# The output bias as a row of the folded values, in place of a one-row matmul

## The edit

`bo` is no longer added by TensorE. It is sent from memory once, straight into partition 96 of the tenth group of `vo_sb`, and column 9 x 128 + 96 = 1248 of `E` is the one that holds ones. The tenth group of `vo_sb` is set to zero once, ahead of that transfer, and ScalarE's eviction of the group in each turn writes its 80 real rows alone. The one-row matmul and its operands `bo_row` and `bo_place` are gone; SyncE waits for the zeros before it sends `bo`.

```diff
--- before.py
+++ after.py
@@ -61,7 +61,7 @@
     SEG_START = [0, 3, 6]
     CHUNKS = [(0, 4), (4, 4), (8, NKT - 8)]
     EPS = 1e-5
-    CONSTS = 11
+    CONSTS = 9
     MAGIC = 12582912.0
     HALF = S // 2
     TAIL_SLOTS = 3
@@ -88,6 +88,7 @@
     ROUND_AT = 11
     VO_ACT = 12
     NV = 3
+    ONE_AT = 96
     NX = 5
 
     x_v = x.rearrange("b (t p) d -> b p t d", p=P)
@@ -141,8 +142,6 @@
         vecs = sb("vecs", [P, 4 * NJ])
         bk8 = sb("bk8", [P, NJ])
         cw = sb("cw", [P, NF, 3])
-        bo_row = sb("bo_row", [1, D])
-        bo_place = sb("bo_place", [1, P])
         row_bc = sb("row_bc", [P, 2 * D + 2])
         gates = sb("gates", [1, 2])
         carrier = sb("carrier", [1, NT])
@@ -405,7 +404,8 @@
                     sp.wait_ge(x_in, 16)
                 sp.dma_start(X[:, 0, rows_h, :], x_v[0, :, rows_h, :]).then_inc(x_in, 16)
             sp.dma_start(wo_sb[:, :, :], wo.rearrange("(j p) n -> p j n", p=P)).then_inc(wo_in, 16)
-            rows = ((bo_row[:, :], bo), (row_in[:, 0:D], ln_gamma), (row_in[:, D:2 * D], ln_beta),
+            sp.wait_ge(const_step, 3)
+            rows = ((vo_sb[ONE_AT:ONE_AT + 1, NKT - 1, :], bo), (row_in[:, 0:D], ln_gamma), (row_in[:, D:2 * D], ln_beta),
                     (row_in[:, 2 * D:2 * D + 1], g_xattn), (row_in[:, 2 * D + 1:2 * D + 2], g_ffn))
             for dst, v in rows:
                 sp.dma_start(dst, v.rearrange("(o d) -> o d", o=1)).then_inc(row_sem, 16)
@@ -454,12 +454,12 @@
                                pattern=[[-1, P]], channel_multiplier=1).then_inc(consts, 1)
             pool.memset(v_blk[:, :, :], 0.0).then_inc(consts, 1)
 
-            pool.memset(E[:, :, HK:HK + 1], 1.0).then_inc(consts, 1)
             pool.memset(xn[:, :, 0:1], 1.0).then_inc(consts, 1)
-            pool.memset(E[:, :, HK + 1:NKT * P], 0.0).then_inc(consts, 1)
-            pool.memset(bo_place[:, :], 0.0).then_inc(const_step, 1)
-            pool.wait_ge(const_step, 2)
-            pool.memset(bo_place[:, HK % P:HK % P + 1], 1.0).then_inc(consts, 1)
+            pool.memset(E[:, :, HK:NKT * P], 0.0).then_inc(const_step, 1)
+            pool.memset(vo_sb[:, NKT - 1, :], 0.0).then_inc(const_step, 1)
+            pool.wait_ge(const_step, 3)
+            one = (NKT - 1) * P + ONE_AT
+            pool.memset(E[:, :, one:one + 1], 1.0).then_inc(consts, 1)
             pool.wait_ge(consts, CONSTS)
 
 
@@ -662,7 +662,9 @@
 
                     wait(act, fold_filled, b, n, NFOLD)
                     if n >= VO_ACT:
-                        nc.scalar.activation(vo_sb[:, FOLDS[n][1], :], fold_bank(n)[:, 0:D], ACT.Copy).then_inc(vo_act, 1)
+                        rows = min(P, HK - FOLDS[n][1] * P)
+                        nc.scalar.activation(vo_sb[0:rows, FOLDS[n][1], :], fold_bank(n)[0:rows, 0:D], ACT.Copy)\
+                            .then_inc(vo_act, 1)
                     for j in range(NV, NJ):
                         if NQ + tiles_of(j - NV)[-1] == n:
                             value_block(j)
@@ -1337,9 +1339,7 @@
                         for j in js:
                             at = P + i * P - j * PAIR
                             last = nc.tensor.matmul(bank[:, 0:D], v_blk[:, j % NV, at:at + P], wo_sb[:, j, :],
-                                                    start=(j == js[0]), stop=(j == js[-1] and i < NKT - 1))
-                        if i == NKT - 1:
-                            last = nc.tensor.matmul(bank[:, 0:D], bo_place[:, :], bo_row[:, :], start=False, stop=True)
+                                                    start=(j == js[0]), stop=(j == js[-1]))
                         last.then_inc(fold_filled, 1)
                     if feed:
                         u_transposed(1)
```

## The program it belongs to

```python
scores = einsum('bqhd,bkhd->bhqk', q, k) / TEMP
attn = softmax(scores, axis=-1)
out = einsum('bhqk,bkhd->bqhd', attn, v).reshape(b, sq, N_HEAD * VALUE_DIM)
out = out @ Wo + bo + residual          # x: (4, 1024, 256), context: (4, 77, 256)
mu, var = mean(out), var(out)
return (out - mu) * rsqrt(var + EPS) * ln_gamma + ln_beta
...
x = x + tanh(g_xattn[0]) * xattn(layernorm(x), ctx, ctx, ...)
x = x + tanh(g_ffn[0]) * ffn(layernorm(x), w1, conv_w, conv_b, w2)
```

## The kernel as it stood

| | |
|---|---|
| median of 3 runs | 676.07 us (675.39 to 679.15) |
| profiled execution | 677.32 us, span 675.4 us |
| busy | PE 538.1 (80%), DVE 478.3 (71%), ACT 421.4 (62%), POOL 313.1 (46%) |
| chain that ended last | issue 32%, POOL 24%, PE 19%, DVE 16%, ACT 7% |
| granted TensorE clock, mean | 0.886 |

### One profiled run, no edit

The page is one execution under the profiler, slowest core; times in us unless marked ns, Lnnn a source line. Parts: engine busy times, 40 slices in busy tenths (PEclk is TensorE's granted clock), DMA queues, the critical chain, the costliest instruction groups (busy, mean ns, idle before and its releaser), DMA issues.

```text
span 675.4 us, 9923 instructions
## 1 busy us (share of the span) xinstructions
PE 538.1 (80%) x2671; PEld 445.3 (66%) x2671; DVE 478.3 (71%) x1028; ACT 421.4 (62%) x1498; POOL 313.1 (46%) x351
## 2 busy tenths in 40 slices
PE   4978987977899977876999976668999779647245
PEld 3666876866688865755788866556888658435123
DVE  1274577436578879857678788975678798758967
ACT  1356664656798842766798943558888636558314
POOL 2022447361347853752268843933367825830021
PEclk9979998997999977966999987888999988769667
DMA  7500000011000000120000000030000000010001
GB/s 271 184 2 1 0 2 0 2 57 37 1 1 0 1 1 0 33 95 32 0 0 0 0 0 32 0 126 1 0 0 1 0 0 1 11 52 0 0 0 63
DMA packets 14682, 17.10 MB, mean 25 GB/s; under 512 B 1490, under 2 KB 13609, under 8 KB 14633
## 3 DMA queue, kind: packets, MB, share of 16 engines
q1 hardware_dynamic: 14633, 16.60, 7.2%
HBM read 12.41 MB, written 4.19 MB: 25 GB/s over the span
## 4 chain that ended last, share of the span: by engine, by line
issue 32%; POOL 24%; PE 19%; DVE 16%; ACT 7%; DMA 1%; POOLq 1%; SPq 0%; DVEq 0%; ACTq 0%
POOL E L515 8%; PE pO L1394 4%; POOL zmax L501 4%; ACT E L675 4%; PE pS L1385 3%; POOL y L528 2%; POOL y L526 2%; POOL y_rstd L519 2%; DVE zmax L1070 2%; DVE Z L1091 2%; PE pH L1421 1%; POOL Z L493 1%; DVE Z L1052 1%; DVE Z L1044 1%; POOL X L531 1%
## 5 line engine op out<-in xcount | busy, mean ns | idle before, releaser
L675 ACT ACTIVATE E<-pS,smax 128x77 f32<-128x77 f32 x512 | 159.5, 370 | 37.1 <-DVE smax L980 37.0
L515 POOL TENSOR_TENSOR E<-E,srec 128x462 f32<-128x462 f32 (+1 forms) x96 | 87.8, 920 | 157.9 <-DVE srec L986 157.7
L1394 PE MATMUL pO<-vo_sb,pT_sb 128*128 128x256 f32 x640 | 145.3, 379 | 0.0
L1394 PEld LDWEIGHTS pO<-vo_sb,pT_sb 128*128 128x128 f32 x640 | 119.7, 190 | 15.3
L675 ACT ACTIVATION_READ_ACCUMULATOR E<-pS,smax 128x1 f32 x512 | 128.7, 252 | 0.0
L619 ACT ACTIVATE pT_sb<-pT 128x512 f32<-128x512 f32 (+1 forms) x96 | 50.3, 534 | 68.9 <-PE pT L1371 68.2
L1385 PE MATMUL pS<-qk_hi,xT_hi 128*128 128x462 f32 (+1 forms) x192 | 79.5, 417 | 3.4 <-DVE xT_lo L920 3.4
L980 DVE TENSOR_REDUCE smax<-pS 128x6 f32<-128x462 f32 (+1 forms) x96 | 55.5, 582 | 33.5 <-PE pS L1385 33.4
L1385 PE MATMUL pS<-qk_lo,xT_hi 128*128 128x462 f32 (+1 forms) x192 | 73.2, 385 | 0.0
L1371 PE MATMUL pT<-ident,E 128*128 128x128 f32 x320 | 54.3, 296 | 18.5 <-POOL E L515 17.5
L1371 PEld LDWEIGHTS pT<-ident,E 128*128 128x128 f32 x320 | 40.8, 151 | 32.4 <-POOL E L515 20.0
(11 more groups left out here) (196 smaller groups left out, 1102.5 us busy)
## 6 DMA issues: line engine op xcount, KB each, us to landing
X<-in_x SPq DMA_DIRECT2D x8, 512.0 KB, 3.5
out<-X SPq DMA_DIRECT2D x8, 512.0 KB, 2.9
E<-in_x SPq DMA_DIRECT2D x3, 512.0 KB, 4.5
Z<-in_L_xattn_Wk SPq DMA_DIRECT2D x1, 1024.0 KB, 5.8
Z<-in_L_xattn_Wv SPq DMA_DIRECT2D x1, 1024.0 KB, 6.6
Z<-in_L_xattn_Wq SPq DMA_DIRECT2D x1, 1024.0 KB, 8.8
wo_sb<-in_L_xattn_Wo SPq DMA_DIRECT2D x1, 1024.0 KB, 6.5
Z<-in_L_ffn_w SPq DMA_DIRECT2D x1, 1024.0 KB, 7.3
```

The source lines that it names most:

```text
L515: pool.tensor_tensor(e, e, r, ALU.mult).then_inc(probs_ready, 1)
L675: last = nc.scalar.activation(E[:, t % 2, h * NK:(h + 1) * NK], pS[:, g, at:at + NK], ACT.Exp, bias=smax[:, t % 2, h:h + 1], accum_out=ssu ...
L1394: last = nc.tensor.matmul(pO[:, 0:D], pT_sb[:, k0 + k, :], vo_sb[:, k0 + k, :], start=(k0 + k == 0), stop=(k0 + k == NKT - 1))
```

## A guess before measuring

The prediction took TensorE to bound the kernel where the change acts. From 676.07 us it took 2.5 us for the removed passes, giving 673.6, then allowed a little for later waits: 673.8 us, range 671.8 to 676.3.

## Measured

The kernel now needs 0.57% less time.

| | before | after |
|---|---|---|
| median of 19 runs each | 676.5 us | 673.2 us |
| ratio after to before | | 0.9943 (0.9926 to 0.9960) |
| span of the profiled execution | 675.4 us | 671.3 us |
| mean granted clock there | 0.886 | 0.890 |

A forecast was written before the change was run, and what follows sets the result against it.

The forecast's parts named there:

- That TensorE is on the path there, with no slack behind it: Value folds to transposes of the hidden input, turn 1: TensorE runs without wait, ScalarE and VectorE wait behind it; 0.63 us.
- 0.63 us in each loop turn and 0.6 us in turn 0, 2.5 us in all: One-row bias matmul: removing its two passes saves 3 x 0.63 us in the loop and an estimated 0.6 us in turn 0.
- That the eviction keeps its time, and that memsets and SyncE's wait cost nothing: Eviction over 80 partitions stays 0.38 us; at the start, memset ends near 4.3 us, before TensorE's 8.05 and SyncE's 14.1 us.
- That later waits may take some of the 2.5 us back, for 673.8 us and a change within 0.5%: Waits behind the removed matmul may lose a little, moving 673.6 to 673.8 us; chance of within 0.5% 0.81.
- That a granted clock lower by 0.01 could turn the sign, to 676.3 us: Matmuls of all four turns: denser work lowers the clock, 1% of 124 us each, 5 us, half on the path.

## Looking back

### Why the prediction was right, and its gain too small

**The cause.** The change makes the kernel faster because TensorE no longer runs a one-row matmul, two passes in each of four turns, between the value folds and the transposes that ScalarE, and VectorE behind it, wait for. With that matmul alone taken out of the kernel before it took 0.9958 of the time (0.9935 to 0.9981); with a one-row matmul of zeros put back into the changed kernel it took 0.9991 (0.9964 to 1.0019), no difference from before. The changed kernel took 0.9943 (0.9926 to 0.9960) of the time of before, and 0.9945 (0.9919 to 0.9972) in a second series.

**That TensorE is on the path there, with no slack behind it: right.** From the last pair of fold passes to the next transposes turn 1 took 1.15 us and takes 0.52 us; ScalarE's copy behind them moved with it, and VectorE's wait for that copy fell from 5.31 to 4.64 us.

**0.63 us in each loop turn and 0.6 us in turn 0, 2.5 us in all: right.** The two traces show 0.63 or 0.64 us in each of the four turns, 2.5 us. The size of it isn't what the passes take: in the experiment with four more one-row matmuls eight passes added 1.73 us, 0.22 us each, so two are worth 0.43 us, as two fold passes took between others of their kind. The other 0.2 us goes with pauses of the weight load: it stood idle for 0.33 us ahead of the one-row pair and for 0.33 us again ahead of the transposes behind it, and without the pair it stands idle once, for 0.29 us, between folds and transposes. Four more matmuls right there paid no second such loss. Ahead of the pair the idle time goes with the change from 128 rows to one: four more matmuls over 128 rows followed the folds with none, and the one-row pair behind them again had 0.33 us. Behind the pair it can't be the rows alone, as the 0.29 us stand between two groups of 128 rows.

**That the eviction keeps its time, and that memsets and SyncE's wait cost nothing: right.** 80 partitions took 0.38 us, as 128 had. The constants were ready at 4.21 us, and TensorE started at 7.94 us, behind a DMA, as before at 8.05 us. One row was misread without harm: the 10.04 us of SyncE from 4.07 us on are not one issue but two with a wait of 9.2 us for a transfer between them, so it is that wait that keeps SyncE until 14.1 us.

**That later waits may take some of the 2.5 us back, for 673.8 us and a change within 0.5%: wrong.** That was the step that failed; the forecast named no wait that would take it. By the first series 3.9 us were measured (2.7 to 5.0), so none was lost and about 1.3 us came on top (by the medians of that series 3.3 us, 0.8 on top). The median, 673.2 us, lies in the range of 671.8 to 676.3, but the ratio of 0.9943 is just over the line of 0.5%, where the forecast gave a chance of 0.15; the interval reaches across that line.

**That a granted clock lower by 0.01 could turn the sign, to 676.3 us: it did not.** The mean clock was 0.890 in the profiled execution, against 0.886. Clock terms of about that size do exist within a turn. In the profiled executions the rest of turn 0 got 1.98 us shorter, with the clock at 1.00 instead of 0.57 from 114 to 122 us, and turn 2 got 2.41 us longer, of which 1.83 us are a down projection of 24 matmuls that took 4.62 us instead of 2.79. The premise was that denser work lowers the clock. With TensorE made to wait about 2 us more a turn, and no work added, the path grew by 9.1 us and the time by 16.6 us (13.1 to 20.0), with matmuls at 1.2 GHz close behind the wait in two of four turns (0.59 us instead of 0.37), and at 2.4 GHz in the other two; the mean clock fell from 0.887 to 0.878. With eight more passes a turn the path grew by 6.9 us and the time by 9.7 us (7.5 to 11.9) with one-row passes and 9.2 us (6.6 to 11.8) with passes over 128 rows, at mean clocks of 0.884 and 0.889. So added idle time of TensorE went with the lowest clock. That taking work away gives clock back isn't shown: with the matmul gone the mean clock was 0.890, 0.890 and 0.887 in three series, and 0.890 with it put back.

The Trainium skill, page "TensorE: Matmul & The Clock Gate", section "What's actually happening", says that the slow clock is the default and that activity releases it; by that rule denser work wouldn't be what lowers the clock. In turn 1 the trace with the added wait agrees: 0.83 in the 10 us around it, 1.00 in the same stretch of before. In its turns 2 and 3 the same wait of 2.31 us left the clock at 1.00.

**What stays open.** The path explains 2.5 of the 3.9 us. The other 1.3 us has a lower bound of 0.2 us by the first interval, and none by the second, whose 0.9972 holds the path's 0.9963. It stands in the longer executions. At the lower quartile of the executions the changed kernel gains 2.9 us in the first series and 1.8 us in the second, which is about the path; at the upper quartile it gains 4.1 us in both. Of 59 executions of the kernel before 26 took over 677 us, and of 12 with a one-row matmul put back 3; of 43 without the matmul (the changed kernel in both series, and the kernel before with it taken out) none did, and the longest took 675.74 us. In the larger set of executions of before, those over 677 us had a mean clock of 0.886 and the others 0.891. So part of the gain is that these long executions no longer come. Why they come with the matmul isn't shown: no trace of one near 680 us was kept, and the mean clocks by kernel (0.888 before, 0.887 for the changed kernel beside it) don't separate the two. Added time cost more than its path too, clear of the noise with one-row passes and with the wait, and not clear of it with passes over 128 rows. A part of about 1 us from the other changes (the moved row, the constants, the smaller eviction) isn't excluded either: with the matmul alone taken out the kernel took 674.03 us and the changed kernel beside it 673.64, in executions that spread over 2 to 4 us. No row shows such a part.

### What to carry to other kernels

A small matmul between two others is worth the distance from the start of its neighbour ahead to the start of its neighbour behind, with and without it, and not its own busy time: here 0.63 us for two passes worth 0.43 us. A constant row that joins a contraction with empty rows left costs no instruction there, and no time that the runs here resolve, so a bias can be placed once, and the eviction must then leave that row alone. In this kernel, with its stretches at 1.2 GHz, a path term of 2.5 us came out of the measurements as 2.8 to 3.9 us: give the range room on both sides of the path sum, and don't take a margin off for later waits that no row shows. Look at the quartiles of the executions and not at the median alone: here the upper ones moved more than the lower ones.

### What the hardware showed that was not expected

- A pass over one row costs TensorE as much as one over 128: eight more passes added 1.73 us in both forms. The Trainium skill, page "TensorE: Matmul & The Clock Gate", section "Step-by-step: what each phase is for", says of the weight load that its time goes by columns and that the number of rows doesn't matter; the two runs agree, for load and matmul together.
- A block of one-row matmuls between 128-row neighbours costs about 0.2 us beyond its passes, once for the whole block: 0.63 us for two passes, 2.36 us for ten.
- Two microseconds of waiting for TensorE in each of four turns cost 16.6 us, where the path grew by 9.1 us.
- The same wait of TensorE was followed by either clock: 2.31 us by 1.2 GHz in turn 1 and by 2.4 GHz in turns 2 and 3 of one execution, and 2.71 us by 1.2 GHz and 2.82 us by 2.4 GHz at the same place of the two kernels.
